# Routing spread over the attention groups, tiles from the embeddings, one Newton chain for two normalisations, neighbour sums finished on GpSimd

### What does this kernel compute?

```python
# x (64, 3, 96, 96) -> 36 patches of 16x16 per image; one class token ahead: 64 x 37 tokens of 192
h = patches @ W.T + b
h = concatenate([cls_tok, h])
# attention block, 12 heads of 16
q, k, v = layernorm(h) @ qkv_w.T + qkv_b
attn = q @ k.T * 16**-0.5
attn = attn - 0.2 * neigh(attn)          # sum of the 8 neighbours in the 37x37 map
h = h + softmax(attn) @ v
# sparse feed-forward: 128 + 128 experts, the top 4 of each softmax, weights renormalised
x2 = layernorm(h)
w_fk = topk_sparsify(softmax((x2 @ W_fk + b_fk) @ emb_fk_n.T), 4)
w_rk = topk_sparsify(softmax((x2 @ W_rk + b_rk) @ emb_rk_n.T), 4)
mid = sum_n w_fk[n] * (x2 @ f_know[n])   # f_know (128, 192, 128)
h = h + sum_n w_rk[n] * (mid @ r_know[n])  # r_know (128, 128, 192)
```

### What was edited?

Tiles are reloaded group by group and routed inside the groups: tile t of `tiles_of(g)` is transposed and its logits made while group g is attended, its top 4 and one-hot rows follow on VectorE around the next embeddings (`prepare`), and its ranks are made in the next group. Batch 0 (now 9 tiles, batch 1 has 10) is planned in group 5, and its slots are computed in groups 6 and 7, with the scatters of tiles 0 to 3 in group 6. The inverse roots for the attention's and the feed-forward's normalisation run in one chain (`factors`, `newton`). VectorE's `cat` goes away: GpSimd makes the neighbour sum and adds it in place in `qk_pad`, now two buffers; the attention output alternates between two PSUM banks. The router's bias becomes a row of `r_mat`. The loops over groups are unrolled. The zero fill of the scatter targets is spread otherwise (wide 0 in groups 0 to 2, wide 1 in 3 to 5).

```diff
-RING_USES = 6
...
-EARLY = (GROUPS - 1) * G_IMG * TOK // ROWS
-BATCHES = ((0, 10), (10, TTILES))
+DONE = [TOKENS if g == GROUPS - 1 else (g + 1) * G_IMG * TOK for g in range(GROUPS)]
+READY = [0] + [DONE[g] // ROWS for g in range(GROUPS - 1)] + [TTILES]
+BATCHES = ((0, READY[4]), (READY[4], TTILES))
...
+def tiles_of(g):
+    return list(range(READY[g - 1], READY[g])) if g >= 1 else []
+def ring_order():
+    uses = [("pixels", 0, u) for u in range(4)]
+    uses += [("project", 0, n) for n in range(2)] + [("pixels", 1, u) for u in range(4)]
+    for g in range(GROUPS + 1):
+        if g + 1 < GROUPS:
+            uses += [("project", g + 1, n) for n in range(2)]
+        uses += [("turned", t, 0) for t in tiles_of(g)] + [("logits", t, 0) for t in tiles_of(g)]
+        if g + 2 < GROUPS:
+            uses += [("pixels", g + 2, u) for u in range(4)]
+    return {use: n for n, use in enumerate(uses)}
+RING_USE = ring_order()
+SLOTTED = {6: [0, 1, 2, 3], 7: [4, 5, 6, 7, 8]}
+SCATTERED = {g: SLOTTED.get(g, []) for g in range(GROUPS - 1)}
...
+            def reload(g):
+                sp.wait_ge(stored, 32 * (g + 1) + 1)
+                if g > 0:
+                    sp.wait_ge(h2r_loaded, 16 * g)
+                lo, hi = READY[g], READY[g + 1]
+                sp.dma_start(h2r[:, lo:hi, :], h2_tiles[:, lo:hi, :]).then_inc(h2r_loaded, 16)
+            sp.wait_ge(tail_zeroed, 16)
+            for g in range(GROUPS):
+                if g + 3 < GROUPS:
+                    load_lines(g + 3)
                 zero_slots(g)
                 store_group(g)
-            zero_slots(GROUPS - 3)
-            zero_slots(GROUPS - 2)
-            zero_slots(GROUPS - 1)
-            store_group(GROUPS - 3)
-            store_group(GROUPS - 2)
-            h2_tiles = h2_dram.rearrange("(t p) d -> p t d", p=ROWS)
-            sp.wait_ge(stored, 32 * (GROUPS - 1) + 1)
-            sp.dma_start(h2r[:, 0:EARLY, :], h2_tiles[:, 0:EARLY, :]).then_inc(h2r_loaded, 16)
-            store_group(GROUPS - 1)
-            sp.wait_ge(h2r_loaded, 16)
-            sp.wait_ge(stored, 32 * GROUPS + 1)
-            sp.wait_ge(tail_zeroed, 16)
-            sp.dma_start(h2r[:, EARLY:, :], h2_tiles[:, EARLY:, :]).then_inc(h2r_loaded, 16)
+                reload(g)
+            for i in range(4):
+                sp.wait_ge(zeroed[i], 16 * (3 if i < 2 else GROUPS))
...
             expert_rows(0)
-            sp.wait_ge(plan_ev[1], 4)
...
-                v = qk_pad[:, q * n:(q + 1) * n, :]
-                pool.tensor_tensor(qk_sum[:, q * n:(q + 1) * n, :], v[:, :, 0:TOK], v[:, :, 2:PAD],
-                                   ALU.add).then_inc(sums_ready, 1)
+                half = qk_pad[g % 2][64:128, q * n:(q + 1) * n, :]
+                if k == 0:
+                    pool.wait_ge(patches_ready, 2 * min(g + 2, GROUPS))
+                    pool.wait_ge(res_ready, max(g, 1))
+                else:
+                    pool.wait_ge(cat_ready, 2 * g + 1)
+                pool.tensor_tensor(qk_sum[64:128], half[:, :, 0:TOK], half[:, :, 2:PAD], ALU.add).then_inc(sums_ready, 1)
+                pool.wait_ge(sums_ready, 2 * g + k + 1)
+                pool.tensor_tensor(half[:, :, 1:1 + TOK], half[:, :, 1:1 + TOK], qk_sum[64:128], ALU.add)\
+                    .then_inc(cat_ready, 1)
+                if k == 1:
+                    pool.wait_ge(cat_ready, 2 * g + 2)
...
+            for g in range(GROUPS - 1):
+                group(g, min(3, GROUPS - 1 - g))
+                for t in SCATTERED[g]:
+                    scatter_x2(0, t)
...
+            def route_transpose(t):
+                u = RING_USE["turned", t, 0]
+                pe.wait_ge(x2t_ready, t + 1)
+                pe.wait_ge(ring_emptied, u + 1)
+                src = x2b[:, t, :] if t < BATCHES[0][1] else x2t[t % 3][:]
+                for j in range(2):
+                    last = pe.transpose(bank[u % 2][0:DH, j * ROWS:(j + 1) * ROWS], src[:, j * DH:(j + 1) * DH], ident[:])
+                last.then_inc(ring_filled, 1)
+            def route_logits(t):
+                u = RING_USE["logits", t, 0]
+                pe.wait_ge(x2T_copied, t + 1)
+                pe.wait_ge(ring_emptied, u + 1)
+                pe.wait_ge(one_row, 1)
+                pe.matmul(bank[u % 2][:, 0:256], x2T[t % 3][:, 0, :], r_mat[:, 0, :], start=True, stop=False)
+                pe.matmul(bank[u % 2][:, 0:256], x2T[t % 3][0:DH, 1, :], r_mat[0:DH, 1, :], start=False, stop=True)\
+                  .then_inc(ring_filled, 1)
...
+            def attention(g):
+                more = GROUPS - 1 - g
+                ts = tiles_of(g)
+                old = tiles_of(g - 1)
+                n_old = len(old)
+                planned = bool(old) and old[-1] + 1 == BATCHES[0][1]
                 scores(g, 0)
                 scores(g, 1)
+                if n_old > 0:
+                    ranks_before(old[0])
                 if more > 0:
                     turn_xn(g + 1)
                 turn(g, 0)
                 scores(g, 2)
                 if more > 0:
                     project(g + 1, 0)
+                if n_old > 0:
+                    ranks_after(old[0])
+                if n_old > 1:
+                    ranks_before(old[1])
                 turn(g, 1)
                 scores(g, 3)
                 if more > 0:
                     project(g + 1, 1)
+                if n_old > 1:
+                    ranks_after(old[1])
+                if n_old > 2:
+                    ranks_before(old[2])
                 attend(g, 0)
                 turn(g, 2)
+                if n_old > 2:
+                    ranks_after(old[2])
                 attend(g, 1)
                 turn(g, 3)
+                if planned:
+                    plan(0, 0)
                 attend(g, 2)
+                for t in ts:
+                    route_transpose(t)
                 if more > 0:
                     project(g + 1, 2)
+                if planned:
+                    plan(0, 1)
                 attend(g, 3)
+                for t in ts:
+                    route_logits(t)
+                if planned:
+                    plan(0, 2)
                 if more > 1:
                     for s in range(2):
-                        to_pixels(g + 2, ring, s)
+                        to_pixels(g + 2, s)
                     for j in range(TILES):
                         embed(g + 2, j, False)
...
+            last_tiles, end_tiles = tiles_of(GROUPS - 1), tiles_of(GROUPS)
+            for t in end_tiles:
+                route_transpose(t)
+                if t - end_tiles[0] < len(last_tiles):
+                    ranks_before(last_tiles[t - end_tiles[0]])
+                    ranks_after(last_tiles[t - end_tiles[0]])
+            for t in end_tiles:
+                route_logits(t)
+            for t in end_tiles:
+                ranks_before(t)
+                ranks_after(t)
+            for part in range(3):
+                plan(1, part)
...
+            def attention(g):
+                more = GROUPS - 1 - g
+                ts = tiles_of(g)
+                old = tiles_of(g - 1)
+                n_old = len(old)
                 exps(g, 0)
                 if more > 0:
                     copy_xnT(g + 1)
                 exps(g, 1)
+                if n_old > 0:
+                    route_rank(old[0])
                 copy_pT(g, 0)
+                for t in ts:
+                    route_x2(t)
                 if more > 0:
                     pad(g + 1, 5)
+                if n_old > 1:
+                    route_rank(old[1])
                 copy_pT(g, 1)
                 exps(g, 2)
                 if more > 0:
                     pad(g + 1, 4)
                 exps(g, 3)
+                if n_old > 2:
+                    route_rank(old[2])
                 copy_pT(g, 2)
                 if more > 0:
                     pad(g + 1, 3)
                 copy_pT(g, 3)
                 if more > 0:
                     pad(g + 1, 2)
+                for t in ts:
+                    route_T(t)
+                for t in ts:
+                    route_logit(t)
                 if more > 1:
-                    pixels(g + 2, 4 + RING_USES * (g + 1) + 2)
+                    pixels(g + 2)
                 if more > 0:
                     replicate(g + 1)
                     quads(g + 1)
-            pixels(0, 0)
+                for t in ts:
+                    route_exp(t)
...
+            def factors(g1, g2):
+                ts = tiles_of(g2) if g2 is not None else []
+                c0, c1 = 0 if g1 is not None else TILES, TILES + len(ts)
+                if ts:
+                    dve.wait_ge(h2r_loaded, 16 * g2)
+                    for t in ts:
+                        ins = dve.bn_stats(st2[:, t, :], h2r[:, t, :])
+                    link(ins)
+                if g1 is not None:
+                    dve.wait_ge(st_ready, g1 + 1)
+                    take(dve)
+                    for j in range(TILES):
```

(202 more changed lines are left out.)

545 lines of the change are left out of this document (247 added, 298 removed).

### Where does the old version spend its time?

How to read it: one execution, slowest core, us unless ns; L and a number is a source line. 1 busy time by engine, 2 the same in 40 slices (tenths; PEclk the granted TensorE clock), 3 DMA queues, 4 the chain that set the end, 5 groups by cost and what they waited for, 6 DMA issues and landing times.

```text
span 923.0 us, 16120 instructions
## 1 busy us (share of the span) xinstructions
PE 633.3 (69%) x4484; PEld 503.2 (55%) x4485; DVE 388.0 (42%) x1370; ACT 343.5 (37%) x738; POOL 374.7 (41%) x381
## 2 busy tenths in 40 slices
PE   3888998899884660376999969998006886678300
PEld 3776887688763440144877858887004554445200
DVE  3537787777776799798500001111111100231032
ACT  3055447544752450261244324434003454344200
POOL 2330333133201004763740037776677700771275
PEclk9979999999998695595599979999557999899755
DMA  5114633664902199622564436765996765686532
GB/s 123 51 53 173 229 105 140 225 226 175 394 13 78 38 216 245 191 75 61 148 170 123 119 106 188 188 182 152 292 337 196 203 157 133 169 221 166 134 98 71
DMA packets 140382, 146.83 MB, mean 159 GB/s; under 512 B 11989, under 2 KB 123902, under 8 KB 140350
## 3 DMA queue, kind: packets, MB, share of 16 engines
q1 hardware_dynamic: 126974, 119.06, 45.5%
q0 software_dynamic: 13376, 27.41, 10.2%
HBM read 73.40 MB, written 73.02 MB: 159 GB/s over the span
## 4 chain that ended last, share of the span: by engine, by line
PE 44%; DVE 15%; DMA 12%; issue 10%; ACT 9%; SPq 6%; POOL 3%; ACTq 1%; POOLq 0%; DVEq 0%
PE bank L945 22%; PE bank L710 7%; DMA wide_dram<-os 7%; PE bank L934 6%; SPq L447 4%; POOL gat L577 3%; DVE pick L1540 2%; ACT qk_pad L1025 2%; PE bank L739 2%; DMA xs<-mid_dram 2%; ACT xsT L1157 1%; PE bank L699 1%; ACT os L1149 1%; DMA h_dram<-h 1%; SPq L351 1%
## 5 line engine op out<-in xcount | busy, mean ns | idle before, releaser
L945 PE MATMUL bank<-matrices,xsT 96*64 (+1 forms) x1696 | 260.0, 307 | 17.4 <-ACT xsT L1157 17.3
L945 PEld LDWEIGHTS bank<-matrices,xsT 96*64 96x64 f32 (+1 forms) x1696 | 206.3, 144 | 54.9 <-issue 36.2
L577 POOL DMA_INDIRECT gat<-wide_dram,slots x152 | 146.3, 962 | 194.3 <-SPq L436 149.0
L934 PE MATMUL bank<-ident,xs 128*96 128x128 f32 (+1 forms) x424 | 84.7, 313 | 90.7 <-DMA xs<-mid_dram 63.2
L569 POOL DMA_INDIRECT wide_dram<-x2b,slots x76 | 78.1, 1028 | 115.7 <-issue 94.8
L934 PEld LDWEIGHTS bank<-ident,xs 128*96 128x96 f32 (+1 forms) x424 | 50.3, 166 | 127.0 <-DMA xs<-mid_dram 61.9
L1571 DVE TENSOR_SCALAR acc<-gat,wts 128x128 f32<-128x128 f32 x19 | 6.1, 319 | 255.3 <-DMA gat<-wide_dram,slots 255.3
L527 POOL TENSOR_TENSOR qk_sum<-qk_pad 128x888 f32<-128x888 f32 x16 | 27.6, 1723 | 175.0 <-ACT qk_pad L1025 135.9
L1157 ACT ACTIVATE xsT<-bank 96x512 f32<-96x512 f32 (+1 forms) x140 | 65.3, 485 | 84.8 <-PE bank L934 84.3
L1149 ACT ACTIVATE os<-bank 64x384 f32<-64x384 f32 x136 | 58.4, 478 | 80.7 <-DMA wide_dram<-os 40.4
L1144 ACT ACTIVATE os<-bank 64x512 f32<-64x512 f32 x72 | 42.6, 591 | 122.0 <-PE bank L945 122.0
(11 more groups left out here) (171 smaller groups left out, 845.6 us busy)
## 6 DMA issues: line engine op xcount, KB each, us to landing
wide_dram<-zeros SPq DMA_DIRECT2D x16, 1248.0 KB, 10.3
xs<-wide_dram SPq DMA_DIRECT2D x72, 192.0 KB, 2.6
mid_dram<-zeros SPq DMA_DIRECT2D x16, 832.0 KB, 12.7
wide_dram<-os SPq DMA_DIRECT2D x68, 192.0 KB, 2.9
matrices<-in_L_ffn_f_know SPq DMA_DIRECT2D x8, 1536.0 KB, 24.9
matrices<-in_L_ffn_r_know SPq DMA_DIRECT2D x8, 1536.0 KB, 17.3
wide_dram<-os SPq DMA_DIRECT2D x72, 128.0 KB, 2.5
xs<-mid_dram SPq DMA_DIRECT2D x68, 128.0 KB, 2.9
```

The source lines that it names most:

```text
L577: pool.indirect_dma_start(gat[i][:, e, :], None, wide_dram[b], bass.IndirectOffsetOnAxis(ap=slots[:, t, k:k + 1], axis=0))\
L934: last = pe.transpose(bank[r % 2][0:kp, c:c + ROWS], src, ident[:])
L945: last = pe.matmul(out_bank[0:W, n * width:(n + 1) * width], xsT[r % 2][0:kp, c:c + W], matrices[0:kp, bass.ds(starts[(r * SB + k) * 2 + h ...
```

### What were the times without the change?

| | |
|---|---|
| median of 3 runs | 924.21 us (920.12 to 925.91) |
| the profiled execution | 924.79 us, span 923.0 us |
| busy: PE, DVE, ACT, POOL | 69%, 42%, 37%, 41% |
| busy of 240 to 250 us, PE, DVE | 8.41, 7.20 us |
| busy of 295 to 300 us, PE, DVE | 1.91, 4.90 us |
| group period (the embedding's end at 161.0, 191.8) | 30.8 us |
| first group store and first reload issued in the tail | 274.33, 286.35 us |
| f_know issues, landing | 319.9 to 357.7 us, 24.9 us median |

### Faster or slower?

The edit cost 5.0% of the run time.

The kernel after takes 968.54 us (median of 10 runs, 962.67 to 983.87), the kernel before beside it 923.44 us (10 runs, 914.36 to 932.74): ratio 1.0501, 95% interval 1.0449 to 1.0552. The change makes the kernel about 5% slower. The profiled execution has a span of 972.4 us against 923.0.

What follows compares the result with a forecast made beforehand. The prediction took full TensorE in the groups and VectorE-bound routing with engine waits behind them as the limits. It summed 924 - 45 (shorter stretch after the last store) + 51 (longer groups) + 4 (gathers) = 934 us, range 912 to 955.

Steps and rivals of the forecast that it cites:

- Where the work goes: In the groups: TensorE is busy 26.78 of 30 us at full clock, VectorE 22.64; routing after the last store fills about 120 us.
- The gain of 45 us behind the last store: Last store to first expert transpose: about 120 us shrinks to 75, bounded by f_know's load, remaining routing hidden.
- 3.4 us of TensorE per tile: In the groups: a tile's logits matmuls, transposes and rank matmuls cost 3.4 us of TensorE, 53 us in all.
- VectorE's part: In the groups: VectorE loses two cats of 1.85 us a group but gains some 3 us of work a tile.
- The groups' growth of 51 us: Attention groups: they grow by 51 us from added routing work, slots and waits, partly swallowed by spare TensorE time.
- idle time of the last groups: Last groups: spare TensorE time swallows part of the cost, but slots (8 x 0.35 us a tile) and waits replace it.
- The joint Newton chain, named as a wait in the forecast: Last groups: the wait for reloaded tiles ahead of the joint chain helps fill TensorE's spare time; no separate size given.
- 4 us more for gathers at the end: End of the kernel: the larger second batch adds about 4 us of gathers.
- The alternative that the forecast gave as the strongest way to a fast kernel: Groups: new work fills TensorE's idle 3 us, growth only 35 us, 918 us total; faster 0.30, within 1% 0.25.

### Why was the prediction wrong?

The prediction was 934 us, 912 to 955, slower by over 1% with a chance of 0.45. The direction held; the time, 968.54 us, lies outside the range. Its main terms were a gain of 45 us behind the last group's store and a growth of the groups by 51 us. The kernel is slower because the attention groups grew by 93 us, from 217.9 to 311.2 us between the first and the last store, while the stretch from the last store to the first expert transpose shrank by only 40 us, from 119.6 to 80.0 us. 31 of the 93 us went away when two things were undone together: a pause that the router's transposes make in TensorE's work, with the half clock behind it, and the slots of batch 0 in the last two groups. The other 62 us stay with the routing work and batch 0's plan inside the groups.

1. *Where the work goes: right.* Before, TensorE is busy 26.78 of 30 us in a steady group at full clock. The change puts routing work into that engine's fullest stretch and takes it out of one where, once the routing is gone, the load of f_know sets the bound.

2. *The gain of 45 us behind the last store: right in its mechanism, 40 us measured.* The last store was expected to need 12 us, and f_know's load to start behind it and to bound the experts' start. The load is issued 13.7 us after the last store begins, and the first expert transpose comes 80 us after it (75 was forecast). The routing that is left hides under the load. With more of it put there (the slots of batch 0 too) the scatters finish last, and the experts still start 79 to 80 us after the last store.

3. *3.4 us of TensorE per tile: the size came out, the reason did not, which is luck.* With the transposes moved behind ready work and the slots of batch 0 moved behind the groups, a steady group with two tiles takes 37.7 us against 30.8 us before, 6.9 us for two tiles. But TensorE is busy only 5.9 us longer in it (33.5 against 27.6 us), and 1.7 us of that are the embedding matmuls, which take 9.75 us instead of 8.06 because part of them still runs below full clock. That leaves 4.2 us for the matmuls of two tiles, 2.1 us a tile; the other 2.7 us are that clock and about 1 us more of waiting. The forecast added up mean durations of logits matmuls that overlap: it has 0.43 us each, where the 8 of two tiles take 2.0 us from first start to last end. Over 16 tiles its 3.4 us would be 54 us; it wrote 53. VectorE's part was put too low: its busy time in such a group rises from 23.1 to 29.5 us although the two neighbour sums of 3.7 us are gone, about 5 us a tile instead of 3.

4. *The groups' growth of 51 us: wrong, and this is the step that failed; it measured 93 us.* The term was the price of the added matmuls at full clock, with a small balance of gains and waits. With the two edits named in point 3 together the growth is 62 us, so 31 of the 42 us that the term was short are shown by runs (ratio to the kernel before 1.0151 instead of 1.0501). The clock had no term, and the rest was put too low.
 - *The order of TensorE's work makes it pause, and the pause halves its clock.* The router's transposes stand ahead of ready work and wait 1.54 us for ScalarE's last copy of the projections; the granted clock is 1.00 ahead of the wait and 0.50 from 168 to 184 us, with TensorE busy 15.36 of these 16 us. The same wait put into the kernel before, with no work added, made it 40 us slower (963.71 against 923.38 us) and each group 6.7 us longer for a pause of 1.77 us. In the kernel after, moving the transposes behind the last attend brought the last store from 401.4 to 386.9 us; so did repeating transposes during the wait, although this adds instructions and doesn't end the wait sooner (387.9 us, 954.04 us in all). Counted from store to store, as the 93 us are, that is 16 us each time; by the run with repeated transposes nearly all of it is the clock's. The Trainium skill, "TensorE: Matmul & The Clock Gate", section "Part 1: The HAM clock gate", says that being throttled is the default and activity releases it; the trace agrees in so far as the clock is back at 1.00 while TensorE works without a pause (178 to 182 us, kernel before with the wait). The same page of the Trainium skill, section "Terms", puts the penalty of throttled time at that time times (1 - K/N), here half. By that rule the 14 us at half clock in each group of the kernel before with the wait would cost 7 us (an estimate); the trace roughly agrees: TensorE's busy time in a group rises by 5.8 us for the same work, from 27.6 to 33.4.
 - *VectorE's pieces in the late groups are on the path.* The prediction saw the slots but expected idle time of the last groups to pay for much of them. The interval that ends with group 6's store rose from 30.9 to 53.3 us, and VectorE is busy in it 41.68 of 53 us, where it was 23.13 of 31. With only the slots of batch 0 moved behind the groups, the last store came 8.6 us sooner; with the transposes moved as well 28 us sooner, where moving the transposes alone gave 14.5. The two intervals, first before, then after (busy time of TensorE, its weight loads, VectorE, ScalarE and GpSimd, then the granted clock, the DMA share and GB/s):

```profile
243.00:274.00 31.00, 26.93 (x245) 22.96 (x242) 23.13 (x57) 18.06 (x28) 5.12 (x3) 1.00 0.37 145
274.00:307.00 33.00, 15.11 (x160) 12.78 (x160) 23.67 (x74) 8.82 (x15) 3.43 (x2) 0.80 0.19 55
...
305.00:358.00 53.00, 42.82 (x289) 34.89 (x287) 41.68 (x145) 22.74 (x48) 8.97 (x5) 0.76 0.11 41
358.00:401.00 43.00, 27.30 (x191) 21.95 (x191) 37.24 (x146) 15.69 (x35) 28.49 (x26) 0.62 0.29 103
```

 After both edits the groups still take 62 us more than before (280.2 against 217.9 us). 27 us of it are in the four intervals up to group 4's store, 6.4 to 7.2 us each, as in point 3. 32 us are in the next two, 45.2 and 47.9 us long, where batch 0 is planned, and 3 us in the last. No run removed the plan from them, so its share stays open; the trace of the kernel after shows TensorE waiting 1.70 and 3.87 us for two of its steps and 1.27 us for a third result of it, with a granted clock of 0.59 from 302 to 326 us, and one of these steps is on the chain that ended last:

```profile
309.43 2.08 DVE passed L1638
```

5. *The joint Newton chain, named as a wait in the forecast: real, but not sized, and open in part.* In the first group TensorE waits 5.3 us for it, ahead of the value matmuls. Ahead of the last group it waits 10.45 us there, and the chain that ended last leads through the store of group 6, its reload and the statistics of the reloaded tiles to these matmuls:

```profile
358.65 11.81 DMA h_dram<-h
370.48 3.42 DMA h2r<-h_dram
373.93 0.89 DVE st L1402 x3
...
375.60 0.57 DVE vals L1446
376.21 5.46 PE bank L792 x16
```

 The last group's wait has two causes that end together: until 0.17 us before the reload lands VectorE is busy with slots and the top 4. With the slots moved behind the groups and the transposes moved, VectorE is done earlier, stands idle for 4.15 us until the reload lands, and TensorE's wait is still 11.35 us. With the chain undone instead, and the reloaded tiles' factors computed behind the values, the first wait is gone, but waits of 2.2 to 4.2 us came ahead of the softmax in most groups, the last group still waited 9.28 us, and the kernel took 988.54 us. What a separate chain elsewhere would give was not tried. A group's store needs 12 us at a DMA share of 0.08 (window 92 to 102 us) before its reload is issued. The Trainium skill, "DMA: Bandwidth & Descriptors", section "Why a DMA increments its semaphore by 16 and not by 1", says that a transfer is spread over the largest number of engines, at most 16, that divides the slowest dimension of both sides. That dimension is 37 tokens here, which by that rule leaves one engine of 16 (an estimate); the trace agrees, with a share of 0.08, little over 1/16, and 25 GB/s in that window.

```profile
92.00:102.00 10.00, 10.00 (x63) 9.79 (x61) 2.95 (x8) 4.84 (x5) 8.47 (x7) 1.00 0.08 25
```

6. *4 us more for gathers at the end, because batch 1 is larger: wrong sign, small.* From the first expert transpose to the end the kernel takes 491 us instead of 496; it makes 68 loads of rows in the first layer instead of 72.

The alternative that the forecast gave as the strongest way to a fast kernel, idle slots of TensorE swallowing the new work, did not come about: its idle slots in a steady group were about 3 us in pieces, and the new work made longer ones.

The sum as measured: 923 + 93 - 40 - 5 + 1 = 972 us, the profiled span.

### What carries over to other kernels?

Work moved into the shadow of a full engine costs its own price there; compare that price with what the freed stretch can give back once its next bound (here the f_know load) takes over. Where an engine's instructions are in fixed order, put an instruction that waits for another engine behind all work that is ready: a wait of 1.77 us in each group of the kernel before cost 6.7 us, because the work behind it ran at half clock. Where the wait stands matters: waits of 1.41 and 1.74 us right behind the embedding matmuls, inside the value matmuls, left the clock at 1.00. Work given to an engine that seems idle can lie on the path of the last groups: look at what each store there waits for. Read the granted clock beside the busy share: here TensorE was as busy as before while doing less.

### What did the runs show of the hardware?

The kernel without the change, with one wait added to TensorE in each group, and the changed kernel show the clock most plainly. One pause of 1.77 us in a TensorE stream that was busy at full clock was followed by some 14 us at half clock, with TensorE busy 13.97 of 16 us meanwhile (kernel before with the added wait). With the pause cut from 1.54 to 0.66 us by filler transposes in the changed kernel, the clock stayed at full for the projection and the logits behind it: 0.70 us for the first pair of logits matmuls against 1.22 us without the filler. A pause of 1.74 us between value matmuls, 2.6 us behind the end of a run of 48 embedding matmuls, left the clock at 1.00 (changed kernel with both edits, 222 to 232 us). What makes the difference between the two places was not tested.
